# Graph layer with nearest neighbours: diagonal tiles of the first product moved into the row-sum stream, the second pass split into high and low halves

**Profile.** How to read it: one execution, slowest core, us unless ns; L and a number is a source line. 1 busy time by engine, 2 the same in 40 slices (tenths; PEclk the granted TensorE clock), 3 DMA queues, 4 the chain that set the end, 5 groups by cost and what they waited for, 6 DMA issues and landing times. The chain is left out here.

```text
span 2973.7 us, 28410 instructions
## 1 busy us (share of the span) xinstructions
PE 2671.0 (90%) x10280; PEld 1726.9 (58%) x10280; DVE 2197.1 (74%) x1263; ACT 1273.0 (43%) x2021; POOL 905.3 (30%) x726
## 2 busy tenths in 40 slices
PE   0344799999999999898899999999999989999998
PEld 0122344445444444465677777777777766887777
DVE  7899888763121000199999999999999996887887
ACT  1121100000010000244566676766666655787776
POOL 0000000000000000000355565545555524888883
PEclk9767889999999999999999999999999999999999
DMA  9999999985778888300233333323333339999997
GB/s 403 422 421 422 422 410 398 375 315 207 281 280 294 295 296 296 132 1 0 77 105 121 103 126 104 126 99 124 115 119 105 116 104 367 382 393 378 372 389 290
DMA packets 154171, 727.31 MB, mean 245 GB/s; under 512 B 20624, under 2 KB 21008, under 8 KB 83376
## 3 DMA queue, kind: packets, MB, share of 16 engines
q1 hardware_dynamic: 139392, 687.93, 61.2%
q0 software_dynamic: 12944, 33.18, 3.3%
q10 hardware_dynamic: 1696, 4.39, 0.4%
HBM read 712.77 MB, written 12.58 MB: 244 GB/s over the span
## 5 line engine op out<-in xcount | busy, mean ns | idle before, releaser
L452 ACT ACTIVATE v<-zz 128x1024 f32<-128x1024 f32 x512 | 523.8, 1025 | 445.6 <-PE zz L988 403.3
L593 POOL TENSOR_TENSOR itL<-ringS,itH 128x512 fp32r<-128x512 f32 x384 | 493.3, 1292 | 344.9 <-ACT itH L459 343.2
L778 DVE MAX8 top<-v 128x8 f32<-128x8192 f32 x64 | 555.8, 8684 | 21.0 <-ACT v L452 20.9
L784 DVE FIND_INDEX8 idx<-top,v 128x8 uint32<-128x8192 f32 x64 | 555.8, 8685 | 0.0
L941 PE MATMUL ab<-v 128*128 128x512 f32 x1088 | 474.2, 595 | 0.0
L986 PE MATMUL zz<-zTH 128*128 128x512 f32 x1024 | 439.4, 429 | 0.0
L837 DVE TENSOR_TENSOR tL<-ringT,tH 128x1024 fp32r<-128x1024 f32 x300 | 362.3, 1252 | 103.3 <-ACT tH L517 100.2
L987 PE MATMUL zz<-zTL,zTH 128*128 128x512 f32 x1024 | 410.1, 400 | 0.0
L988 PE MATMUL zz<-zTH,zTL 128*128 128x512 f32 x1024 | 408.5, 399 | 0.0
L892 PE MATMUL ab<-ring,v 128*128 128x512 f32 x608 | 281.6, 623 | 113.3 <-DMA ring<-adj_in 62.0
L656 POOL DMA_INDIRECT nbr<-hs_dram,I x256 | 347.0, 1355 | 88.4 <-issue 83.4
(11 more groups left out here) (121 smaller groups left out, 2895.2 us busy)
## 6 DMA issues: line engine op xcount, KB each, us to landing
v<-adj_in SPq DMA_DIRECT2D x264, 1024.0 KB, 5.2
ringT<-adj_in SPq DMA_DIRECT2D x160, 1024.0 KB, 7.6
ring<-adj_in SPq DMA_DIRECT2D x128, 1024.0 KB, 13.3
ringS<-adj_in SPq DMA_DIRECT2D x384, 256.0 KB, 3.1
v<-x_in ACTq DMA_DIRECT2D x8, 512.0 KB, 8.3
h_dram<-v POOLq DMA_DIRECT2D x8, 512.0 KB, 8.2
xr<-x_in SPq DMA_DIRECT2D x16, 256.0 KB, 6.5
nbr<-hs_dram,I POOLq DMA_INDIRECT x256, 6.2
```

The costliest lines, as they stand in the source:

```text
L452: act.activation(v[:, (t % 2) * N + p * ZP:(t % 2) * N + (p + 1) * ZP], zz[(t * NP + p) % 3][:, :], ACT.Copy).then_inc(v_copied, 1)
L593: pool.tensor_tensor(itL[:, i % HL], ringS[:, i % RS], itH[:, i % HL].bitcast(F32), ALU.subtract).then_inc(lo_ready, 1)
L778: dve.max(top8[:, t % BLK], v[:, (t % 2) * N:(t % 2 + 1) * N]).then_inc(maxed, 1)
L784: dve.max_index(idx8[:, t % BLK], top8[:, t % BLK], v[:, (t % 2) * N:(t % 2 + 1) * N]).then_inc(top_found, 1)
```

**Old kernel.**

- median of 3 runs: 2976.22 us (2970.36 to 2982.49)
- profiled execution, time and span: 2975.5 us, span 2973.7 us
- PE, DVE, ACT, POOL busy: 90%, 74%, 43%, 30%
- last row-sum product (L900) starts: 733.9 us
- first product of the search (L981) starts: 1237.8 us

**Task.**

```
h = relu(layernorm(x))                       # x 8192 x 128
d = 1 / sqrt(rowsum(A))                      # A 8192 x 8192, symmetric pattern, values differ
z = leaky_relu((d * (A @ (d * h))) @ W1 + b1, 0.1)
d2 = max(|z_i|^2 + |z_j|^2 - 2 z @ z.T, 0)
S = exp(-sqrt(d2 + 1e-10) / 2), only the 4 largest of each row kept
A2 = S + A;  d' = 1 / sqrt(rowsum(A2))
out = x + (d' * (A2 @ (d' * h))) @ W2 + b2
```

**Change tried.** The order of the tiles in a row of the first pass becomes `stream(ib)`: the known tiles are spread among the others and the diagonal tile comes last. Each diagonal tile is kept in the ring and multiplied in the next row's part of the stream, behind the known tiles of its first five positions. The second pass has 120 tiles. For them ScalarE makes a rounded copy (high) of each half tile, VectorE the rest (low), and TensorE sums high x high, high x low and low x high in fp32r. The scaled h is split in the same way, its low part on GpSimd during the first pass. The steps to z come at fixed distances behind the last tile of their row, and the row of squares is stored to DRAM and loaded from there at the end.

```diff
+        def stream(ib):
+            order, low, high = [], 0, ib + 1
+            for pos in range(C - 1):
+                if (pos + 1) * ib // (C - 1) > low:
+                    order.append(low)
+                    low += 1
+                else:
+                    order.append(high)
+                    high += 1
+            return order + [ib]
...
+        def first_order(ib):
+            own = [(ib, jg) for jg in range(ib)]
+            if ib:
+                own.insert(sum(jg < ib for jg in stream(ib)[0:5]), (ib - 1, ib - 1))
+            return own
...
+        second_tiles = [(i, k) for i in range(C - 1) for k in range(i + 1, C)]
+        ZS = [C - 1] + list(range(C - 1))
+        z_from = [1] + [last_second[i] for i in range(C - 1)]
+        END = SECONDS + 14
+        def z_at(m, lag):
+            return [q for q in range(C) if z_from[q] + lag == m]
...
         def _(sp):
+            def free_first(n):
+                sp.wait_ge(summed, n + 1)
+                if n in used_at:
+                    sp.wait_ge(used, used_at[n] + 1)
             for n in range(N1):
                 s = n % RB
                 if n >= RB:
-                    sp.wait_ge(summed, n - RB + 1)
-                    ib, pos = divmod(n - RB, C)
-                    if pos >= C - ib:
-                        sp.wait_ge(used, known(ib) + pos - (C - ib) + 1)
-                sp.dma_start(slot1(s), at[n // C, (n // C + n) % C].rearrange("p r w -> p (r w)")
+                    free_first(n - RB)
+                sp.dma_start(slot1(s), at[n // C, stream(n // C)[n % C]].rearrange("p r w -> p (r w)")
                              ).then_inc(a_loaded[s], 16)
-            for m, (q, ib, jg) in enumerate(second_tiles):
+            for m, (i, k) in enumerate(second_tiles):
                 s = m % 4
                 if m < 4:
...
+                    free_first(N1 - RB + m)
                 else:
-                    sp.wait_ge(used, KNOWN + m - 4 + 1)
-                sp.dma_start(slot1(s), at[ib, jg].rearrange("p r w -> p (r w)")).then_inc(a_loaded[s], 16)
+                    sp.wait_ge(sh_ready, 2 * (m - 4) + 2)
+                    sp.wait_ge(sl_ready, 2 * (m - 4) + 2)
+                sp.dma_start(slot1(s), at[i, k].rearrange("p r w -> p (r w)")).then_inc(a_loaded[s], 16)
+            for q in range(2):
+                sp.wait_ge(sq_stored[q], 32 * (C // 2))
+            sp.wait_ge(second_done, 2 * SECONDS)
+            for h in range(2):
+                for q in range(4):
+                    row = 32 * q + h
+                    sp.dma_start(sqrow[row:row + 1].bitcast(F32),
+                                 sq_dram[h:h + 1].rearrange("o (c q w) -> o c q w", q=4, w=W)[:, :, q]
+                                 ).then_inc(sqrow_in, 16)
...
         def _(act):
+            act.wait_ge(used, FIRSTS)
+            act.wait_ge(hs_low_made, C - 1)
+            act.wait_ge(rs_ready, C)
+            for m in range(END):
+                if m < SECONDS:
+                    act.wait_ge(a_loaded[m % 4], 16 * (N1 // RB + m // 4) + 16)
+                    if m < C - 1:
+                        split_h(m + 1)
+                    high_second(m, 0)
+                    high_second(m, 1)
+                for q in z_at(m, 6):
+                    square_z(q)
+                for q in z_at(m, 7):
+                    copy_z(q)
+                for q in z_at(m, 11):
+                    copy_sqt(q)
...
         def _(dve):
+            for m in range(END):
+                if m < SECONDS:
+                    low_second(m, 0)
+                    low_second(m, 1)
+                for q in z_at(m, 2):
+                    add_second(q)
+                for q in z_at(m, 5):
+                    make_z(q)
+                for q in z_at(m, 8):
+                    low_z(q)
+                for q in z_at(m, 9):
+                    split_sq(q)
...
         def _(pe):
             for ib in range(C):
-                for jg in range(ib):
...
+                for pair in first_order(ib):
+                    first_tile(*pair)
                 pe.wait_ge(summed, (ib + 1) * C)
...
+            first_tile(C - 1, C - 1)
+            def second_tile(m, i, k):
...
+                for r in range(JT):
+                    hn = 2 * m + r // 2
+                    if r % 2 == 0:
+                        pe.wait_ge(sl_ready, hn + 1)
+                    u = k * JT + r
+                    first, end = k == i + 1 and r == 0, k == C - 1 and r == JT - 1
+                    cols = slice(r % 2 * W, (r % 2 + 1) * W)
+                    pe.matmul(dst, hs_high[:, u], sH[:, hn % 4, cols], start=first, stop=False)
+                    pe.matmul(dst, hs_high[:, u], sL[:, hn % 4, cols], start=False, stop=False)
+                    last = pe.matmul(dst, hs_low[:, u - JT], sH[:, hn % 4, cols], start=False, stop=end)
...
+            for m in range(END):
+                if m < SECONDS:
+                    second_tile(m, *second_tiles[m])
+                for q in z_at(m, 3):
+                    times_w1(q)
+                for q in z_at(m, 5):
+                    turn_z(q)
+                for q in z_at(m, 8):
+                    turn_sq(q)
```

More of the change, by code:

```diff
@@ L67, in gnn_kernel @@
         negones = sb("negones", [P, P], F32R)
-        sqrow = sb("sqrow", [P, C // 4, W], F32R)
         rowsum = sb("rowsum", [P, T])
@@ L78, in gnn_kernel @@
         one = sb("one", [P, 2])
-        spare = sb("spare", [P, 2])
         searched = ExitStack()
@@ L84, in gnn_kernel @@
         searched.close()
+        split = ExitStack()
+        hs_high = sb("hs_high", [P, T, D], F32R, split)
+        split.close()
         ownH = sb("ownH", [P, RAW, D], F32R)
@@ L93, in gnn_kernel @@
         early = ExitStack()
-        sums = sb("sums", [P, 2, TW], F32, early)
         w1s = sb("w1s", [P, D], F32, early)
@@ L97, in gnn_kernel @@
         wt = sb("wt", [P, W], F32, early)
-        zr = sb("zr", [P, 2, W], F32, early)
         junk = sb("junk", [P, 2, P], F32, early)
@@ L104, in gnn_kernel @@
         rr = sb("rr", [P, 2, JT], F32, early)
+        with ExitStack() as high_rows_only:
+            hh = sb("hh", [P, 2, W], F32R, high_rows_only)
+        zr = sb("zr", [P, 2, W], F32, early)
+        with ExitStack() as first_pass:
+            sb("under_sums", [P, 4 * HW], F32, first_pass)
+            sums = sb("sums", [P, 2, TW], F32, first_pass)
+        sH = sb("sH", [P, 4, HW], F32R, early)
+        sL = sb("sL", [P, 4, HW], F32R, early)
         early.close()
@@ L109, in gnn_kernel @@
         stage = sb("stage", [P, JT, D])
+        sqrow = sb("sqrow", [P, C // 4, W], F32R)
         items = ExitStack()
@@ L127, in gnn_kernel @@
         tail.close()
+        zTH = sb("zTH", [P, N], F32R)
         zTL = sb("zTL", [P, N], F32R)
-        zTH = sb("zTH", [P, N], F32R)
+        hs_low = zTL[:, 0:(C - 1) * W].rearrange("p (t d) -> p t d", d=D)
         zz = [ctx.enter_context(nc.psum_tensor(f"zz{i}", [P, ZP], F32)) for i in range(3)]
@@ L141, in gnn_kernel @@
         hs_dram = nc.dram_tensor("hs_dram", (N, D), F32, kind="Internal").ap()
+        sq_dram = nc.dram_tensor("sq_dram", (2, N), F32, kind="Internal").ap()
         hs_rows = hs_dram.rearrange("(t p) d -> p t d", p=P)
@@ L173, in gnn_kernel @@
         sqt_copied = sem("sqt_copied")
-        sqrow_in = [sem(f"sqrow_in{i}") for i in range(2)]
+        sq_stored = [sem(f"sq_stored{i}") for i in range(2)]
+        sqrow_in = sem("sqrow_in")
+        hh_ready = sem("hh_ready")
+        hs_low_made = sem("hs_low_made")
+        hs_high_made = sem("hs_high_made")
+        sh_ready = sem("sh_ready")
+        sl_ready = sem("sl_ready")
+        second_done = sem("second_done")
         zz_ready = sem("zz_ready")
@@ L214, in gnn_kernel, with place_of @@
         out_stored = [sem(f"out_stored{i}") for i in range(4)]
-        N1 = C * C
[L219 to L226, removed]
+        def stream(ib):
[8 more added lines that the diff above has]
+            return order + [ib]
+        def place_of(ib, jg):
+            return ib * C + stream(ib).index(jg)
+        def first_order(ib):
[3 more added lines that the diff above has]
+            return own
+        N1 = C * C
+        first_list = [pair for ib in range(C) for pair in first_order(ib)] + [(C - 1, C - 1)]
+        used_at = {place_of(ib, jg): i for i, (ib, jg) in enumerate(first_list)}
+        FIRSTS = len(first_list)
+        second_tiles = [(i, k) for i in range(C - 1) for k in range(i + 1, C)]
+        SECONDS = len(second_tiles)
+        last_second = {i: m for m, (i, k) in enumerate(second_tiles)}
+        ZS = [C - 1] + list(range(C - 1))
[3 more added lines that the diff above has]
+            return [q for q in range(C) if z_from[q] + lag == m]
         def slot1(s):
@@ L293, in _ @@
                 if n >= RB:
-                    sp.wait_ge(summed, n - RB + 1)
-                    ib, pos = divmod(n - RB, C)
-                    if pos >= C - ib:
```

(150 more changed lines are left out.)

**After the run.** Run time stayed within half a per cent, up by 0.25%.

The kernel takes 2984.32 us after the change (median of 20 runs, 2970.47 to 2997.48) and 2977.26 us before (20 runs). The ratio is 1.0025 with a 95% interval of 1.0014 to 1.0036: 7 us slower, less than half a per cent. The two profiled executions differ by 5.0 us (spans of 2978.7 and 2973.7 us), and behind that small number stand two large ones.

The account below looks back on a forecast made before the run. Loads and VectorE's adds bound the first pass until about 480 us, then TensorE; TensorE's fp32 product bound the second. First pass loses about 90 us, second gives back about 80: 2988 us, range 2930 to 3030.

Parts of the forecast that it names:

- two large terms: First pass about 90 us longer; second pass and z 425 us in place of 504, about 80 us saved.
- the three outcomes: Whole kernel against before: faster 0.33, same 0.25, slower 0.42.
- The held slot loses 75 us in ten rows: First pass: position 7's load waits for the diagonal tile's slot; rows 46 to 50 us, not 40 to 42.
- The rest of the first pass loses 15 us: Last rows, TensorE's: extra diagonal tile partly repaid by the even order, last diagonal bare behind the stream; 15 us more.
- VectorE limits the second pass, at 395 us: Second pass: two subtractions a tile, 314 us with gaps, plus some 75 us of z steps; estimated 395 us.
- its rival: Held slot costs only 3 us a row, second pass at TensorE's 3.0 us a tile: about 2915 us; faster 0.33.
- Start, last z and the row of squares: 30 us: Second pass to search: about 30 us for start, last z and the square row's way through DRAM, atop 395 us.

**Why the change moved the time by only 7 us, and where the forecast was off.**

**The main cause.** The second pass became 100.6 us shorter and the first pass 103.3 us longer. The first pass lost its time to one wait: a diagonal tile keeps its slot in the ring of eight until its row's sums have been turned into scales and TensorE has multiplied it, in the middle of the next row. The load that needs this slot, at position 7 of the next row, can't be issued before that, and neither can any load behind it in the same queue. With two slots set aside for the diagonal tiles, and all products, the order and the second pass unchanged, the last row-sum product started at 740.9 us in place of 837.2, and the kernel took 2885.36 us, 0.9686 of the time before (0.9647 to 0.9725), where the change as made gives 1.0025. With the ring of eight kept and 15 of the 16 diagonal products left out, so that one tile alone was held, it started at 734.9 us. The hold thus ate a gain of about 3 per cent.

In the traces the wait shows on the queue rather than on an engine. In the row that starts at 417.25 us, the issue of position 7 came 0.04 us after ScalarE began to copy the finished sum of the diagonal product away (437.65 and 437.69 us), the tile landed 4.7 us later, and VectorE sat idle for 9.85 us. In the Trainium skill, "DMA: Bandwidth & Descriptors" (section "Anatomy of one DMA — SWDGE (gpsimd) path") says that DMA engines do not wait on semaphores: a wait is taken by the issuing sequencer ahead of dispatch. The trace agrees: SyncE issued eight loads together within 4.3 us of the release, although most of the slots they went to had been free before, and from 430 to 437 us the DMA engines moved nothing.

What the hold costs went with TensorE's granted clock as well. In the rows 3, 4, 6, 9, 10 and 11 the clock was 1.00 during the diagonal product, which took 3.7 us, and VectorE waited 7.7 to 7.8 us; in the rows 2, 5 and 8 it was 0.57 to 0.71 on average, the product took 5.2 to 6.6 us, and the wait was 9.3 to 10.6 us. In the last rows TensorE had other products to finish first, and the wait grew to 17.3 us in row 15.

**The forecast, step by step.** It said 2988 us with a range of 2930 to 3030, and had its two large terms with the right signs: a first pass 90 us longer and a stage from there to the search 80 us shorter. They measured 103.3 and 100.6 us; neither had the right size. A change of less than 2 per cent either way, which is what came, was given the least chance of the three outcomes (0.25).

- *The held slot loses 75 us in ten rows: too small.* The mechanism held. Rows 1 to 10 took 512 us in place of 418, a loss of 94 us; the hold undone alone was worth 96 us over the whole first pass. Rows were forecast at about 50 us with the layernorm and 46 without; they took 50 to 54 (rows 1 to 7) and 49 to 51 (rows 8 to 12). The mis-sized term is the stretch of adds between the landing of position 7 and the scales of the next row: 14 adds of 2.29 us were counted as 33 us, but the tiles land 2.48 us apart, and the first add of a row needs two of them, so VectorE waits there too (4.10 us before the add at 468.70 us). From 442.4 to 480.8 us that stretch took 38.4 us. From the issue at 437.69 us to the next of its kind at 486.76 us it was 49.1 us: besides these 38.4, 4.7 for the landing, 2.2 for scales and scaling, 3.7 for the product.
- *The rest of the first pass loses 15 us: too much.* With the hold gone, the first pass ended 7.0 us after that of the kernel before. The diagonal products cost 6 to 17 us, though 15 of them at 3.49 us are 52 us of TensorE's time; that the rest went into idle time of TensorE, which was busy for 240.5 of the 380 us from 100 to 480 us before the change, is argued and not measured. With 15 of the diagonal products left out the first pass ended at 734.9 us, and at 740.8 us with the known tiles in one block again, so the spread order is not what cost time.
- *VectorE limits the second pass, at 395 us: wrong.* TensorE does, at 367.7 us or 3.06 us a tile; the forecast had this pace, 3.0 us a tile, only in its rival. Twelve products start 0.233 us apart, 2.80 us a tile, and the steps to z take the rest; TensorE was busy for 98 to 99 per cent of the time from 850 to 1150 us. VectorE's share was counted too high twice: the 240 subtractions took 1.222 us each, 293 us in all, where 314 were counted with gaps, and the steps of z cost it about 3.6 us a row and not 4.7. Yet it stands close behind: with a third of the products left out, the stage took 349.6 us and TensorE waited 92.2 us for the low halves, with VectorE busy for 93% and the DMA engines for 97% of a window of 100 us.
- *Start, last z and the row of squares: 30 us.* They took 36 us: 13.1 us from the last row-sum product to the first split product, and 22.5 us from the last one to the search, of which 8.3 us waited for the row of squares from DRAM (2.7 us before).

The errors in the first pass together made its loss 13 us too small, those in the second made that stage 22 us too long, so they partly cancel. That the total came within 4 us is luck; its parts were forecast less well.

**What made the split worth while.** A plain fp32 product of 512 columns leaves two records 0.43 us apart, 0.86 us in all; one split product takes 0.233 us, so three of them take 0.70 us. Both were read where the granted clock was 1.00. In the Trainium skill, "FP8 and Floating Point Precision" (section "TensorE Precision Notes") says that true FP32 takes four passes through the array. The ratio here is 3.7, near to that; at this ratio three products in place of one save a fifth of TensorE's time, and the two engines that make the halves have to keep up. The split is not all of the 100.6 us. From the first to the last product, the second pass took 492.5 us for 136 tiles before, 3.62 us each, and 367.7 us for 120 after. As an estimate from these rows, the 16 tiles that left it are worth 58 us and the cheaper products of the others 67 us; the stretches before the first and behind the last product gave 24 us back.

**What to carry to other kernels.**

A tile that is kept in a ring for a result of its own row holds back the load that comes one ring length later, and with it everything behind that load in the queue; count from the release of the slot through the next landing back to the same release, and compare it with the time of a row. Before work is moved into a stream, look for buffers that sleep at that time: here 16 KB a partition, set aside for the second pass alone, were enough to turn no gain into 3 per cent. When a stage goes from one engine's limit to several engines' near-equal ones, sum each engine from the durations of its instructions in their pipelined spacing, for here a gap added to each of 240 subtractions helped to choose the wrong engine.

**What was not expected of the hardware.**

Loads landed 2.48 us apart, a megabyte each, both before and after the stop, and the first after the stop took 4.7 us from issue to landing although nothing else was in flight when it was issued (seven more loads followed it within 4.3 us). So the release of a held slot is followed by nearly 5 us in which no tile lands, on top of the wait for the release itself. In the profile it is put down to the load (153.9 us ahead of the adds from the ring's second half) and not to the product that held the slot; it is found only by placing the queue's issues beside the engines.
